# Earlier loads, experts in blocks of 128 rows, and a rearranged recurrence in a two-layer decoder kernel

**Profiler page.** The page is one execution under the profiler, slowest core; times in us unless marked ns, Lnnn a source line. Parts: engine busy times, 40 slices in busy tenths (PEclk is TensorE's granted clock), DMA queues, the critical chain, the costliest instruction groups (busy, mean ns, idle before and its releaser), DMA issues. The chain is left out here.

```text
span 2898.8 us, 46615 instructions
## 1 busy us (share of the span) xinstructions
PE 2404.2 (83%) x15636; PEld 1764.5 (61%) x15636; DVE 1769.0 (61%) x4318; ACT 1326.8 (46%) x3308; POOL 836.8 (29%) x777
## 2 busy tenths in 40 slices
PE   4777699999995899698999999778687878647774
PEld 3555456666664677467898999645455555425553
DVE  6666688888885888540000000065689999957884
ACT  1222167777774445342222222133456666535663
POOL 1000056666663444430000000170111212114553
PEclk9999899999998999799999999889899999968996
DMA  3000010100102301611121211340100000010001
GB/s 75 1 0 0 25 35 28 33 29 29 33 24 84 128 32 40 175 68 35 61 68 61 67 61 61 77 132 24 28 22 15 22 15 14 6 36 19 19 16 51
DMA packets 135221, 126.87 MB, mean 44 GB/s; under 512 B 44720, under 2 KB 126455, under 8 KB 134184
## 3 DMA queue, kind: packets, MB, share of 16 engines
q1 hardware_dynamic: 120936, 104.02, 12.1%
q0 software_dynamic: 5760, 12.87, 1.5%
q10 hardware_dynamic: 8384, 8.24, 0.9%
HBM read 82.30 MB, written 40.95 MB: 43 GB/s over the span
## 5 line engine op out<-in xcount | busy, mean ns | idle before, releaser
L1949 DVE COPY ex_y<-ex_ps_y 112x512 f32<-112x512 f32 x40 | 27.7, 691 | 519.2 <-PE ex_ps_y L1916 519.2
L1916 PE MATMUL ex_ps_y<-moe_w,ex_hT 128*112 128x256 f32 x1280 | 282.9, 379 | 0.0
L1938 ACT ACTIVATE ex_hT<-ex_ps_h 128x448 f32<-128x448 f32 x160 | 86.9, 543 | 408.0 <-PE ex_ps_h L1906 408.0
L876 ACT ACTIVATE ca_es<-ca_scores,ca_nm 125x112 f32<-125x112 f32 x1024 | 257.3, 402 | 27.6 <-DVE ca_nm L735 27.5
L1906 PE MATMUL ex_ps_h<-ex_xT,moe_w 128*128 128x224 f32 x1280 | 251.0, 355 | 1.1 <-ACT ex_xT L1930 1.1
L1916 PEld LDWEIGHTS ex_ps_y<-moe_w,ex_hT 128*112 128x112 f32 x1280 | 223.7, 177 | 46.4
L1906 PEld LDWEIGHTS ex_ps_h<-ex_xT,moe_w 128*128 128x128 f32 x1280 | 244.0, 192 | 4.4 <-ACT ex_xT L1930 1.5
L1980 POOL DMA_INDIRECT co_rows<-expert_out,moe_batch_slots x64 | 63.8, 997 | 622.0 <-issue 622.0
L735 DVE TENSOR_REDUCE ca_nm<-ca_scores 125x8 f32<-125x896 f32 x192 | 198.9, 1075 | 45.5 <-PE ca_scores L824 45.5
L937 POOL TENSOR_TENSOR ca_folded<-ca_es 125x896 f32<-125x896 f32 x96 | 200.2, 2085 | 72.1 <-ACT ca_es L876 65.1
L824 PE MATMUL ca_scores<-ca_qm,ca_kT 64*125 64x448 f32 x768 | 179.8, 572 | 5.5 <-ACT ca_es L876 3.0
(11 more groups left out here) (472 smaller groups left out, 5795.7 us busy)
## 6 DMA issues: line engine op xcount, KB each, us to landing
moe_w<-L_ffn_moe_w SPq DMA_DIRECT2D x16, 1024.0 KB, 16.5
ca_ct<-ctx SPq DMA_DIRECT2D x32, 375.0 KB
expert_in<-ma_zeros SPq DMA_DIRECT2D x7, 1280.0 KB
ex_xr<-expert_in SPq DMA_DIRECT2D x40, 224.0 KB, 2.7
expert_out<-ex_y SPq DMA_DIRECT2D x40, 224.0 KB, 2.4
ck_ct<-ctx ACTq DMA_DIRECT2D x16, 375.0 KB
ck_ct<-ctx SPq DMA_DIRECT2D x16, 375.0 KB
lc_cx<-context_by_head SPq DMA_DIRECT2D x64, 64.0 KB
```

The lines of the kernel that those rows point to most:

```text
L876: last = nc.scalar.activation(es[:, t, a * S:(a + 1) * S], ps_s[0:TN, 2 * i + h // 4, h % 4 * S:(h % 4 + 1) * S], ACT.Exp, bias=nm[:, t, a ...
L1916: last = nc.tensor.matmul(ps_y[p % 2][0:S, b * D:(b + 1) * D], hT[:, p % 2, f, b * S:(b + 1) * S], w2s[:, p // PER, f], start=f == 0, stop ...
L1938: nc.scalar.activation(hT[:, p % 2, 2 * h:2 * h + 2].rearrange("p f n -> p (f n)"), ps_h[h][:, 0:2 * R2], ACT.Gelu).then_inc(g_done[h], 1)
```

**Starting point.**

| what | value |
|---|---|
| time, median of 3 | 2903.91 us (2903.59 to 2906.33) |
| the profiled execution: its own time | 2900.65 us |
| span of its trace | 2898.8 us |
| busy, share of the span | PE 83%, VectorE 61%, ScalarE 46%, GpSimd 29% |
| linear attention, 100 to 350 us | PE busy 196.10, VectorE 167.25 of 250 |
| its product with `wv` (L524), PE idle ahead of it there | 23.2 us, released by the residual on VectorE (L487) |
| experts, 1400 to 1500 us | PE busy 100.00, ScalarE 23.24, VectorE 4.84 of 100 |
| dispatch begins: 1175 to 1185 us | PE busy 0.00 of 10 |
| recurrence, 2200 to 2500 us | VectorE busy 277.33, PE 241.52, ScalarE 199.11, GpSimd 54.94 of 300 |

**Reference program.**

```python
# layer 0
x = x + linear_attention(norm(x))                    # gated, causal
x = x + cross_attention(norm(x), context)            # 16 heads
h = x + causal_attention(norm(x))                    # then top-2 of 8 experts
slot = ...                                           # 1120 rows of room for each expert
exp_in = padded_tokens.reshape(8, 1120, 256)
act = gelu(einsum('ech,ehf->ecf', exp_in, moe_w1))   # f = 1024
exp_out = einsum('ecf,efh->ech', act, moe_w2)
x = h + sum of each token's two expert rows, by gates
# layer 1
decay, value = ...                                   # ternary-weight products of rms_norm(norm(x))
dc = decay.reshape(b, n, 64, d)                      # chunks of 64 steps
cum_decay = exp(cumsum(log(clip(dc, 1e-10)), axis=2))
intra = cum_decay * cumsum(vc / clip(cum_decay, 1e-10), axis=2)
states = intra + cum_decay * last_state_of_chunk_before
x = norm(x) + x + gated(states)                      # then linear cross-attention, int8 projection
```

**Change tried.** Loads: the cross-attention's weights and its first two context blocks are issued in the linear attention, the key weights and first context blocks of dispatch in the causal attention, those of combine in the experts, those of the recurrence at the end of combine. Linear attention: the output product goes to the bank of the transposes (`ps_t`). Experts: three turns of up to three blocks of 128 rows (the last block has 96), nine blocks for each expert. Combine: `some` (the sums of gathered rows) moves from lag 0 to lag 2, the key work ahead of it. Recurrence: one scan over all chunks for the decay, two operations for the carry, normalized rows on ScalarE, the addition on GpSimd left out for it, and other orders of the pipelines.

```diff
@@ linear_attention
+            following.load(sp)
...
-                    last = nc.vector.scalar_tensor_tensor(x, ps_v[0:S, b * D:(b + 1) * D], rr[:, b:b + 1],
+                    last = nc.vector.scalar_tensor_tensor(x, ps_t[0:S, b * D:(b + 1) * D], rr[:, b:b + 1],
...
             def transposed(k, p):
+                if later(k):
+                    pe.wait_ge(x2_done[p], k)
...
             def values(k, p):
-                if not (isinstance(k, int) and item(k, p) == 0):
-                    pe.wait_ge(x2_done[1 - p], k + p)
+                after(k, p, pe, vb_done)
...
-                        last = nc.tensor.matmul(ps_v[0:S, b * D:(b + 1) * D], gT[:, i, b * S:(b + 1) * S],
+                        last = nc.tensor.matmul(ps_t[0:S, b * D:(b + 1) * D], gT[:, i, b * S:(b + 1) * S],
@@ moe_attention
+            side.load(sp)
+            side.fetch_first(sp)
@@ experts
-    R2 = 2 * S
-    PER = CAP // R2
+    BL = 3
+    R = BL * P
+    PER = -(-CAP // R)
+    LAST = CAP - (PER * BL - 1) * P
...
+            def fetch_beside(k, p):
+                if p < side.ring() and not later(k):
+                    side.fetch(sp)(0, p)
...
-                for h in range(4):
-                    after(k, p, pe, g_done[h])
-                    for j in range(2):
-                        f = 2 * h + j
-                        for i in range(DC):
-                            last = nc.tensor.matmul(ps_h[h][:, j * R2:(j + 1) * R2], w1s[:, p // PER, i, f * P:(f + 1) * P],
-                                                    xT[:, p % 2, i], start=i == 0, stop=i == DC - 1)
+                for f in range(FC):
+                    if not (isinstance(k, int) and FC * n(k, p) + f < HB):
+                        pe.wait_ge(g_done, FC * n(k, p) + f - HB + 1)
+                    for i in range(DC):
+                        last = nc.tensor.matmul(ps_h[(FC * p + f) % HB][:, 0:count(p)], w1s[:, p // PER, i, f * P:(f + 1) * P],
+                                                xT[:, p % 2, i, 0:count(p)], start=i == 0, stop=i == DC - 1)
...
-                        last = nc.tensor.matmul(ps_y[p % 2][0:S, b * D:(b + 1) * D], hT[:, p % 2, f, b * S:(b + 1) * S],
+                        last = nc.tensor.matmul(ps_y[b][0:r, 0:D], hT[:, p % 2, f, b * P:b * P + r],
@@ combine
+            following.fetch_first(act)
...
-            pipeline(dve, count, [(some, 0), (side.lows_null(dve), 2), (side.scaled_null(dve), 3)], count)
+            pipeline(dve, count, [(side.lows_null(dve), 2), (side.scaled_null(dve), 3), (some, 2)], count)
@@ gated_recurrence, VectorE: d0, d4, d5
-                rows.normed(2 * n(k, p), xl[:, 0])
-                rows.normed(2 * n(k, p) + 1, xl[:, 1]).then_inc(m["xl_done"], 1)
...
-                for b in range(2):
...
-                    last = V.scalar_tensor_tensor(h[:, b], xl[:, b], r, g_pre[:], ALU.mult, ALU.mult)
-                ch.link(last)
+                ch.link(V.tensor_tensor(h[:], xl[:], g_pre[:].unsqueeze(1).to_broadcast([S, 2, D]), ALU.mult))
...
-                V.tensor_scalar(flat(aT), ps_at[:, 0:2 * N2], 1e-10, None, ALU.max).then_inc(m["at_read"], 1)
+                V.tensor_scalar(opens[:, :, 0:CH + 1:CH], ps_at[:, 0:2 * N2].rearrange("p (j n) -> p j n", n=S)[:, :, 0:CH + 1:CH], 1e-10, None, ALU.max)
+                V.scalar_tensor_tensor(flat(aT), ps_at[:, 0:2 * N2], 1e-10, flat(inside), ALU.max, ALU.mult).then_inc(m["at_read"], 1)
...
-                for j in range(2 * DC):
-                    for lo, hi in ((0, CH), (CH, S)):
-                        last = V.tensor_tensor_scan(cum[:, j, lo:hi], aT[:, j, lo:hi], zero[:, 0:hi - lo], 1.0, ALU.mult, ALU.add)
-                ch.link(last)
+                ch.link(V.tensor_tensor_scan(flat(cum), flat(aT), flat(opens), 0.0, ALU.mult, ALU.add))
...
-                for j in range(2 * DC):
-                    last = V.scalar_tensor_tensor(rec[:, j, CH:S], cum[:, j, CH:S], rec[:, j, CH - 1:CH], rec[:, j, CH:S],
-                                                  ALU.mult, ALU.add)
+                ch.link(V.tensor_tensor(carry[:], cum[:, :, CH:S], rec[:, :, CH - 1:CH].to_broadcast([P, 2 * DC, S - CH]), ALU.mult))
+                V.tensor_tensor(rec[:, :, CH:S], rec[:, :, CH:S], carry[:], ALU.add).then_inc(m["rec_done"], 1)
@@ gated_recurrence, ScalarE (new)
+            def normed(k, p):
+                after(k, p, act, "h_done")
+                for b in range(2):
+                    i = 2 * n(k, p) + b
+                    last = A(xl[:, b], rows.batch(i), ACT.Identity, bias=at(lower, i), scale=at(shrink, i))
+                last.then_inc(m["xl_done"], 1)
+
+            def doubled(k, p):
+                after(k, p, act, "xr_done", 4)
+                for b in range(2):
+                    i = 2 * n(k, p) + b
+                    last = A(xx[:, p, b], rows.batch(i), ACT.Identity, bias=at(shift, i), scale=at(grow, i))
+                last.then_inc(m["xx_done"], 1)
@@ gated_recurrence, GpSimd
-                nc.gpsimd.tensor_tensor(xx[:, p], rows.batch(2 * n(k, p), 2), xl[:], ALU.add).then_inc(m["xx_done"], 1)
...
-            pipeline(g, UN, [(add, 3), (signal, 2), (normed, 0), (gated, 1)], 4)
+            pipeline(g, UN, [(gated, 1), (add, 3), (signal, 2)], 4)
```

More of the change, by code:

```diff
@@ L694, in load @@
                     sp.wait_ge(t_done, n(k, p) - 1)
-                sp.dma_start(ct[:, p], ctx[n(k, p)].rearrange("(c t) n -> t c n", c=TC)).then_inc(c_ready[p], 16)
+                    loads.rows(sp, n(k, p), p)
             def store(k, p):
@@ L1374, in __init__ @@
         self.keys, self.nc, self.wide, self.first, self.count, self.unroll = keys, nc, wide, first, count, unroll
-        self.banks = [own.enter_context(nc.psum_tensor(f"{name}bank{i}", [P, 512], FP32)) for i in range(6 if wide else 2)]
+        self.name = name
         self.weights = sem("weights")
@@ L1389, in __init__, with open @@
             sem(m) for m in ("nk_ready", "most_done", "null_made", "sum_done", "plus_done", "cx_done"))
+    def open(self, own):
+        self.banks = [own.enter_context(self.nc.psum_tensor(f"{self.name}bank{i}", [P, 512], FP32)) for i in range(6 if self.wide else 2)]
+        return self
     def n(self, k, p):
@@ L1422, in load, with fetch_first, fetch @@
         self.keys.load_weights(sp, self.weights)
-    def fetch(self, eng):
+    def fetch_first(self, eng):
+        for p in range(self.ring()):
+            self.fetch(eng)(0, p)
+    def fetch(self, eng, since=0):
         def fn(k, p):
+            if isinstance(k, int) and self.n(k, p) < since:
+                return
             self.after(k, p, eng, self.b_made if self.wide else self.t_made, 2, self.ring())
@@ L1693, in scaled, with dispatch @@
         return fn
-def dispatch(nc, lg, rows, slots, gates, of_batch, xin, w, w1s, w2s, ternary, keys, count, c):
+def dispatch(nc, lg, rows, slots, gates, of_batch, xin, w, w1s, w2s, ternary, side, c):
     with ExitStack() as own:
@@ L1711, in dispatch @@
         ternary.stage(own, sem)
-        side = Beside(keys, own, "di_ck_", True, 0, count, count)
+        side.open(own)
+        count = side.count
         block = own.enter_context(nc.Block())
@@ L1744, in _ @@
             side.have_weights(pe)
-            pipeline(pe, count, [(offsets, 0), (side.key(pe, 0, 1, 2, 3), 2), (side.gathered(pe), 3), (side.exps_t(pe, 0, 1, 2), 2),
+            pipeline(pe, count, [(side.key(pe, 0, 1, 2, 3), 2), (offsets, 2), (side.gathered(pe), 3), (side.exps_t(pe, 0, 1, 2), 2),
                                  (side.transposed(pe), 1), (side.weighted(pe), 3), (totals, 0)], count)
@@ L1934, in gelus @@
             def gelus(k, p):
[L1935 to L1939, removed]
+                after(k, p, act, m2_done, 2, BL)
+                for f in range(FC):
+                    act.wait_ge(h_done, FC * n(k, p) + f + 1)
+                    nc.scalar.activation(hT[:, p % 2, f, 0:count(p)], ps_h[(FC * p + f) % HB][:, 0:count(p)], ACT.Gelu).then_inc(g_done, 1)
             pipeline(act, UN, [(copy_t, 0), (gelus, 0)], U)
@@ L1945, in copy_y, with combine @@
             def copy_y(k, p):
-                dve.wait_ge(m2_done, n(k, p) + 1)
                 if not (isinstance(k, int) and n(k, p) < 2):
-                    dve.wait_ge(y_stored[p % 2], 16 * turn(k, p))
-                nc.vector.tensor_copy(y[:, p % 2].rearrange("s b n -> s (b n)"), ps_y[p % 2][0:S, :]).then_inc(y_done, 1)
+                    dve.wait_ge(y_stored[p % 2], 32 * turn(k, p))
+                for b in range(BL):
+                    r = rows_of(p, b)
+                    dve.wait_ge(m2_done, BL * n(k, p) + b + 1)
+                    nc.vector.tensor_copy(y[0:r, p % 2, b], ps_y[b][0:r, 0:D]).then_inc(y_done, 1)
             pipeline(dve, UN, [(copy_y, 1)], U)
-def combine(nc, rows, base, slots, gates, yout, x_out, keys, at, count):
+def combine(nc, rows, base, slots, gates, yout, x_out, side, following):
     with ExitStack() as own:
@@ L1963, in combine @@
```

(3 more changed lines are left out.)

225 lines of the change are left out of this document (129 added, 96 removed).

**Forecast.** Stages run one behind the other, PE full in the experts and VectorE fullest in the recurrence; gains 40 (experts) + 43 (loads ahead, combine's order) + 11 (linear attention) + 18 (recurrence) = 112 us, 103 kept: 2801 us, range 2768 to 2842.

**After the run.** Faster: a run takes 4.5% less time than it did.

The changed kernel took 2775.18 us (median of 4 runs, 2771.28 to 2777.46) against 2905.12 us (2903.59 to 2906.89) for the kernel before: a ratio of 0.9551, 95% interval 0.9535 to 0.9568, or 130 us less. The trace of the profiled execution (2777.46 us) spans 2775.7 us, 123.1 us less than that of before.

The account below looks back on a forecast made before the run.

Parts of the forecast that it names:

- Experts, 40 us forecast: Experts stage, PE busy 100 of 100 us: 28 us from down product, 8 from up product, 4 from fewer turns.
- The 28 us for 128 fewer down records: Experts' down product: nine blocks for ten leave 1152 of 1280 matmul records; 128 x 0.221 = 28 us go.
- The 8 us for fewer, longer records of the up product: Experts' up product: same columns in fewer, longer records, 0.196 us for 224 columns before; 8 us given.
- 4 us for fewer turns: Experts: fewer turns for each expert save 4 us, part of the 40 us.
- Linear attention, 11 us forecast: Value product waited 23.2 us for the residual, which now has another bank; half comes back, 11 us.
- Start of cross-attention, 8 us forecast: PE idled 15.0 us for context rows; loads ahead gain 8 us, since the statistics ahead of the stage stay.
- dispatch, 8 forecast: Start of dispatch, where PE idled 10 us: loads ahead gain 8 us.
- Combine, 27 us forecast: PE idled 16.5 us for context rows, 18.0 behind VectorE's sums; load and new order gain 27 us, 64 gathers stay.
- Recurrence, 14 us for the operations and 4 for earlier loads forecast: VectorE, fullest engine at 277 of 300 us, loses 23 us of work; 14 counted, plus 4 at the start: 18.
- Its strongest way to the slower side: Recurrence's new order: 8 us more ScalarE-VectorE waits in each of 16 steps, 128 us, giving 2920 us; slower 0.03.
- The 9 us kept back for collisions: Whole kernel: of the 112 us sum only 103 us were kept, for gains that collide.
- the 112 us of the sum: Whole kernel, stages one behind the other: 40 + 43 + 11 + 18 = 112 us gained.

**Why the prediction was right, and where its terms were off.**

The prediction gave 2801 us in a range of 2768 to 2842; 2775.2 us was measured. The direction and the sum of separate stages held. The cause of the 130 us: no single one, but four places that lie one behind the other, each tried by putting the thing back; the microseconds in these brackets are those of the stage in the trace. TensorE's experts stage lost a tenth of the records of its down product, the second of each expert (27 us: with ten blocks in the same long turns the kernel took 2802.9 us). Linear attention's value product no longer waits for a bank that the output product holds (26 us: 2805.5 us with the bank put back). Combine's key work no longer stands behind the sums of gathered rows (28 us: 2808.4 us with the sums first). The recurrence's new operations and new orders together give 17 us of the stage (434.8 us from first to last row transpose with both put back, 417.4 us changed; the kernel took 2799.4 us). The loads ahead are worth 21 us (2796.5 us without them), of which about 10 lie in combine and count only with its new order. These overlap, and the last two stages drift by up to 10 us in the whole times, so they are not to be added to 130.

That the sum came out so near is partly luck: the terms of the experts (12 us too much) and of linear attention (16 us too little) nearly cancel.

- Experts, 40 us forecast, 28.2 came. The 28 us for 128 fewer down records at 0.221 us was right (282.9 to 252.8 us busy). The 8 us for fewer, longer records of the up product and 4 us for fewer turns were the mistake: the up product went from 251.0 to 247.2 us. It was 0.196 us for 224 columns before and 0.32 us for at most 384 after (247.2 / 768), so it already cost by its columns, and TensorE had no idle time between turns to win.
- Linear attention, 11 us forecast, 26.6 came: the largest mis-sized term. The prediction took half of the idle time that the profile shows ahead of the value product, and that half was right (idle fell by 13.5 us: the 29.0 us ahead of that product went, and 20.4 us of waits for VectorE came up ahead of the next one). It left out that TensorE's clock sat at 0.94 there: the value product's eight records behind waits of about 2 us took 3.44 us in some steps and 1.98 us in others, and with these waits gone the clock rose to 0.99 and busy time fell by another 13.5 us. With the bank put back both returned.
- Start of cross-attention, 8 us forecast, 4.9 came; dispatch, 8 forecast, 10.8 came, with 3.3 us given back before the experts' first transpose. The 3.3 us stay also with the loads put back. The prediction had no term for them: the router's small product was moved behind the first key products, VectorE's routing work waits for it, and TensorE then stood idle 14.2 us for the first exponentials and not 8.5 us. No run puts that order back, so it is read from the traces and not shown. At cross-attention the first transpose of the rows came 9.5 us sooner, near the forecast, but 4.7 us of it were lost again before the first weighted values: TensorE waited 2.84 us for the values on VectorE and not 0.20 us, and more of its records ran slow (four key records in 2.26 us and not 1.44 us).
- Combine, 27 us forecast, 28.8 came. Right in size and in the reason, a queue in which waiting work stands ahead of ready work; the load and the order were counted side by side, though, and the load alone gives only 1 us while the order is bad (10.3 us once it is good).
- Recurrence, 14 us for the operations and 4 for earlier loads forecast, 20.7 us came and about 1 (24.0 to 22.6 us) at the start, none of which went when the loads were put back. The size was near by luck, the reason was not right. VectorE's work was counted well: 23 us less forecast, 24.1 us less measured in the same old orders (389.1 to 365.0 us). The failed step is from there to time: it was argued from VectorE's 92% that less work for it shortens the step, and ScalarE's 64 new passes were put at about 0.4 us each and took 0.54 us (34.5 us in all). With the new operations in the old orders the stretch from first to last row transpose took 454.1 us against 434.8, since VectorE then waited 2.8 us in a step for TensorE's product behind ScalarE's copy of the context: one of ScalarE's new passes stood ahead of that copy, and the product's records ran slow in most steps (4.57 us for 24 and not 2.94 us). With the old operations the new orders gave nothing (434.9). The prediction gave the orders no part in the gain. Its strongest way to the slower side, waits between ScalarE and VectorE, is what happened in the kernel with the old orders, at 1.3 us a step (19.3 / 15) and not 8.
- The 9 us kept back for collisions were not needed in the sum: the stages up to the last two sum to 116.6 us less, more than the 112 us of the sum.
- The last two stages gave 6.5 us in the pair of traces with no change in their code. They took 331.7 to 333.2 or 340.2 to 341.5 us in traces of other kernels with the same code, so this part is put down to drift.

**What to carry to other kernels.**

Read an in-order queue for work that waits for a slow producer and stands ahead of work that is ready: moving the sums behind the key work in combine was worth as much as cutting a tenth of TensorE's largest product, and made an earlier load count at all. On a chain through several engines that are all above 60% busy, taking work off the fullest one gains only if what is put on the others stays off the path: price the receiver's order, not only its busy share. Before moving a small product behind ready work, look at which engine's queue waits for it, as the traces of dispatch suggest. Where TensorE idles a microsecond or two in each step, count the slow records behind the gap as well as the gap.

**What the hardware showed that was not expected.**

Short waits of TensorE cost twice here. In linear attention, PE's idle time of 60.1 us in 288 went with a mean granted clock of 0.94 and eight value records at 3.44 us in some steps, 1.98 us in others (two levels, 1.2 and 2.4 GHz); with 46.6 us idle in 261 the clock was 0.99 and all 128 value records took 379 ns, the fast level. In the recurrence of the changed kernel the same appears: TensorE waits 2.07 us for a copy (`gr_q3T`) that stands behind the square root on ScalarE, and twelve records of the next product take 6.39 us. Timeline of PE, after:

```profile
2153.42 1.12 PE L2471 MATMUL gr_ps_v<-tw_w_down,gr_q3T 128*112 128x256 bf16 x8 [2.07 <-ACT gr_q3T L2559]
...
2155.54 6.39 PE L1529 MATMUL gr_ck_bank<-ck_wkv,ck_cT 128*125 128x512 f32 x12
```

In a kernel that has only ScalarE's square root moved ahead of the context's copies (2773.2 us) this wait is gone from the list of waits, and over 1960 to 2360 us PE's clock was 0.98 for 0.91 and its busy time 333.21 us for 347.17. So the higher busy share of PE in the changed recurrence (87%, 81% before) is partly the same work at a lower clock.

VectorE's instructions take longer beside GpSimd's. The product for `gr_hh` took 1.21 us in a step of before, with GpSimd idle meanwhile, and takes 1.83 us after, where GpSimd's addition `gr_xr` runs beside it; timelines of VectorE and GpSimd, after:

```profile
2204.79 1.83 DVE L2399 SCALAR_TENSOR_TENSOR gr_hh<-gr_th,gr_zz 112x1024 f32<-112x1024 f32 x1
2204.08 1.45 POOL L2631 TENSOR_TENSOR gr_xr<-gr_xx,gr_rt 112x512 f32<-112x512 f32 x1
```

Over the stage that is 27.5 us for 19.4 us. With the old operations in the new orders, GpSimd's addition `gr_xx` lies beside the multiply for `gr_h`, and its 32 records took 31.0 us and not 16.2 us. So an order that costs no wait can still cost VectorE's time; which operands make two instructions slow each other was not tried.

A change of ScalarE's function table took 1.28 us in each of about two switches a step, with the next activation 0.02 us behind it (2213.60 to 2214.90 us on ScalarE's timeline, in the kernel with the new operations in the old orders). The Trainium skill, "ScalarE: Activation LUTs", section "What ACT_TABLE_LOAD costs", gives about 1283 ns for the load and about 1380 ns for a drain with every switch. The load agrees with the trace; the drain does not show in it, where the activation before ends at 2213.59 us (2212.65 + 0.94) and the load begins at 2213.60, so here a switch is counted at 1.3 us.

A scan costs little to start: 128 short ones of 64 or 48 elements cost 22.9 us in all and 16 long ones of 448 cost 17.5 us, so running eight chunks in one instruction saved 5.4 us, not several times that. The Trainium skill, "DVE: opcode table, instruction layouts, handler registers and perf-mode slots", section "6. Datapath and trigger behaviour", says that the built-in scan runs at half throughput. The trace agrees roughly: 1092 ns for 448 elements, 1.75 times the 624 ns that a multiply of two tiles of the same shape took before.
